# First attention with float32r operands in two row tiles, value products in halves, the first unit projected directly

## The chip, the core and the metric

The kernel runs on one core of a Trainium2 chip. The metric is the device time of one execution in microseconds (us), lower is better; the time of a kernel is the median of its runs.

## What is computed

Two transformer layers on x of shape (2, 1024, 128), in float32. The first layer's attention is the part that the change touches: sixteen heads of eight features, one key head and one value head shared by all of them, softmax over 1024 keys. After it come a mixture of experts, a second attention and a feed-forward, which stay as they are.

```python
def _L0_attn_ref(x, Wq, Wk, Wv):
    scale = 1.0 / np.sqrt(DK)                       # DK = 8, NH = 16
    q = (x @ Wq.T).reshape(B, S, NH, DK).transpose(0, 2, 1, 3)
    k = x @ Wk.T
    v = x @ Wv.T
    dist = jnp.einsum('bhqd,bkd->bhqk', q, k) * scale
    dist = jax.nn.softmax(dist, axis=-1)
    att = jnp.einsum('bhqk,bkd->bhqd', dist, v)
    return att.transpose(0, 2, 1, 3).reshape(B, S, DIM_V)
...
x = x + _L0_attn_ref(_layernorm(x, axis=-1), L0_attn_Wq, L0_attn_Wk, L0_attn_Wv)
x = x + _L0_ffn_ref(_layernorm(x, axis=-1), ...)
x = x + _L1_attn_ref(_layernorm(x, axis=-1), ...)
x = x + _L1_ffn_ref(_layernorm(x, axis=-1), ...)
```

## The kernel before

The tokens are cut into four chunks of 512. The first attention (`first_attention`) works in 16 units: a unit `u` is one chunk of queries (`u // 4`) times four heads. Keys are taken in eight tiles of 128 (`kt`) of the unit's batch entry.

For each unit three things are done. First the maxima: for each of 4 query tiles and 4 heads a row of 1024 scores is computed in two matmuls (`maximum`, line 360, into two pairs of banks in turn) and reduced by DVE (`reduce`, line 594). The negated maxima are cut into parts by GpSimd (`parts`, lines 682 to 688), transposed on PE (`negated`, line 390), copied by ACT (line 526) and sent by a DMA (`rows`, line 727) into extra rows of the query operand, so that a score matmul already subtracts the maximum. Then, for each key tile, four score matmuls (`scores`, line 373, keys by queries, in two banks in turn), four exponentials on ACT (line 519) and four float32 value products (`values`, line 380, each of two matmuls, in four column tiles of 32) that sum up in one bank. Last, ACT copies the sums out (line 532), PE transposes them (`outputs`, line 404), and DVE divides and adds them to x (`add_result`, lines 608 to 614).

To keep float32 precision, query and key are cut into three bfloat16 parts each. The operands hold all nine products of parts as rows: 9 x 8 features = 72 rows, 3 rows for the maximum, 96 with padding. The key operand is built by one projection with a stacked weight and by splits on ACT and DVE (`split`, `take_k_high`, `take_k_middle`). The query operand is built by splits on ACT, DVE and GpSimd (`low`, line 668), and by nine DMAs of 128 KB for each chunk (`copies`, line 723), each of which turns 128 partitions of 1 KB into 8 rows of 16 KB; GpSimd zeroes the padding first (`zeros`, line 673). All DMAs are issued by SP on one queue, in the order written there.

PE, ACT, DVE, GpSimd and SP each run a program of their own; semaphores order them. The order within an engine is written out by hand. In a unit, PE issues for each key tile: first score, two halves of a maximum, second score, the whole value block of the key tile before, third score, a half, fourth score, a half. A score waits until the exponential two before it has freed its bank. The maxima in a unit belong to the next unit and the one after it; before unit 0, PE computes those of unit 0 and the first four (`EARLY`) of unit 1. Units 1 to 14 run in hardware loops (`Fori`).

Before unit 0, all four chunks are normalised (`Norm`, lines 78 to 119), projected (lines 343 to 351) and cut. In the last unit the normalisation of the next stage runs in between (`next_norm`), and GpSimd begins to split the first expert weights (`gpsimd_weights`), which SP loads after the last `rows`.

Of the kernel before, what the change touches and what calls it, by code (L numbers as in the profile page):

```python
# [22 lines left out]
P = 128  # L23
# [3 lines left out]
CH = 512  # L27
# [10 lines left out]
UNITS = CHUNKS * GROUPS  # L38
STACK = 96
SCALE0 = float(1.0 / np.sqrt(DH0))  # L40

PRODUCTS0 = [(n // 3, n % 3) for n in range(9)]
MROW = DH0 * len(PRODUCTS0)

# [137 lines left out]
def build(nc, x_in, wq0, wk0, wv0, marks0, rw, rb, gate_w, up_w, down_w, wqk1, wv1, wo1, g1, wg2, wu2, wd2, out):  # L182
    ctx = ExitStack()
    with ctx:
# [3 lines left out]
        def sem(name):  # L188
# [7 lines left out]
            "parts": sb("parts", [P, 4, 3, CH], BF16),  # L196
        }
        x, xnT = b["x"], b["xnT"]
        ident, ident16 = b["ident"], sb("ident16", [P, P], BF16)
# [6 lines left out]

        arena = sb("arena", [STACK, UNITS * HG * CH], BF16)

# [33 lines left out]
        def router_products(pe, tiles):  # L242
# [3 lines left out]
            for t in tiles:  # L246
# [4 lines left out]
        first_attention(nc, ctx, sb_first, sem, b, norms, norm_banks, banks, pair_banks, arena, split,  # L251
                        router_products, w_up, s_exp_w, s_gu, probs, work, ident16,
                        s_x, s_w0, x_dram, wq0, wk0, wv0, marks0,
# [9 lines left out]

        y_sb = sb("y_sb", [P, PAIRS + 1, SEQ])
# [7 lines left out]
def first_attention(nc, ctx, sb, sem, b, norms, norm_banks, banks, pair_banks, arena, split_ops, router_products, w_up,  # L272
                    s_exp_w, s_gu, probs, work, ident16,
                    s_x, s_w0, x_dram, wq0, wk0, wv0, marks0, later_loads):
# [3 lines left out]
    q_op = arena[:, :].rearrange("r (u h n) -> r u h n", u=UNITS, h=HG)  # L278
    q_rows = arena[:, :].rearrange("r (c m) -> r c m", c=CHUNKS)
    k_op = sb("k_op", [STACK, TOKENS], BF16)  # L280
    v_op = sb("v_op", [P, TILES, 32])
    wq_sb, wk_sb, wv_sb = sb("wq0_sb", [P, P]), sb("wk0_sb", [P, STACK]), sb("wv0_sb", [P, DH0])


    k_marks = sb("k_marks", [STACK, 3])
    q_parts = b["parts"]
    k_high, k_middle = (sb(f"k_{n}", [STACK, CH], BF16) for n in ("high", "middle"))
    q_rest = work[:, 0:CH]
    k_rest = work[0:STACK, CH:2 * CH]
    tops = sb("tops", [P, UNITS, TPC, HG])  # L290
    zero = sb("zero", [P, TPC, HG])
    neg, neg_rest = sb("neg", [P, TPC, HG]), sb("neg_rest", [P, TPC, HG])
    neg_parts = sb("neg_parts", [P, TPC, 3, HG], BF16)
    neg_t = sb("neg_t", [3 * HG, CH], BF16)
    pv_sb = work[:, 2 * CH:3 * CH]
    recip = sb("recip", [P, TPC, HG])
# [1217 lines left out]
```

## Time and profile before

| | us |
|---|---|
| median of 3 runs | 1082.28 (1082.17 to 1083.49) |
| profiled execution, time | 1080.62 |
| profiled execution, span of the core | 1078.6 |
| PE busy / DVE busy / ACT busy / GpSimd busy | 975.4 / 666.3 / 596.6 / 93.8 |

In the views below, PE is the matmul side of TensorE and PEld its weight loads, DVE is VectorE, ACT ScalarE, POOL GpSimd, SP the engine that issues DMAs. An entry in square brackets is the idle time of the engine just before a row, and what ended it. The ends of matmuls are modelled, so starts are read rather than ends. The granted clock is a share of 2.4 GHz: 1.00 is 2.4 GHz, 0.50 is 1.2 GHz. A float32 matmul is two instructions.

### The profile page before, as it was taken

To read this page: it belongs to the slowest core of one execution; us is meant where nothing else is said; L and a number is where in the kernel's file an instruction comes from. 1 tells how busy PE (TensorE), PEld (TensorE's weight loads), DVE (VectorE), ACT (ScalarE), POOL (GpSimd) and SP (SyncE) were. 2 spreads that over 40 slices of the span, in tenths; PEclk is the share of its full clock that TensorE was granted. 3 is DMA by queue.
4 is the path that set the end of the run, shared out by engine and by line. 5 is a ranking of instruction groups with operands and counts; after the bars stand their busy time and mean duration, and the time that the engine had idled before them with its cause. 6 is when DMAs were issued, how large, how long until landed. Compare 5 with 4: busy or idle time off the path is not lost. (4 is left out here: it accounts for less than half of the span.)

```text
span 1078.6 us, 17107 instructions
## 1 busy us (share of the span) xinstructions
PE 975.4 (90%) x5144; PEld 434.2 (40%) x5144; DVE 666.3 (62%) x1146; ACT 596.6 (55%) x1016; POOL 93.8 (9%) x147
## 2 busy tenths in 40 slices
PE   3459999999999999978999995799899899989998
PEld 2202222222222222226888882233233363333386
DVE  6467787777878778665655573355456456545533
ACT  3116777777777777773222233467567527656631
POOL 5100000000000000030131302000000000000000
PEclk9658999999999999988999995799899899989999
DMA  2553000000000000012010107523242222400001
GB/s 57 61 65 38 1 0 0 0 1 2 1 1 0 1 0 1 2 30 67 16 29 15 29 1 87 65 32 45 33 49 32 32 32 33 55 7 0 0 1 40
DMA packets 31412, 25.91 MB, mean 24 GB/s; under 512 B 3536, under 2 KB 31120, under 8 KB 31376
## 3 DMA queue, kind: packets, MB, share of 16 engines
q1 hardware_dynamic: 31376, 25.44, 16.2%
q8 instruction: 22, 0.36, 0.1%
q14 instruction: 14, 0.11, 0.1%
HBM read 6.88 MB, written 1.05 MB: 7 GB/s over the span
## 5 line engine op out<-in xcount | busy, mean ns | idle before, releaser
L594 DVE TENSOR_REDUCE tops<-pair 128x1024 f32 (+1 forms) x256 | 303.8, 1220 | 80.5 <-PE pair L360 79.6
L519 ACT ACTIVATE probs<-bank 128x512 f32<-128x512 f32 x496 | 277.0, 596 | 101.3 <-PE bank L373 96.3
L1225 ACT ACTIVATE probs<-pair 128x1024 f32<-128x1024 f32 x192 | 151.2, 812 | 107.3 <-PE pair L1105 106.8
L373 PE MATMUL bank<-arena,k_op 96*128 (+1 forms) x496 | 191.5, 390 | 12.5 <-DMA arena<-neg_t 6.8
L360 PE MATMUL pair<-k_op,arena 96*128 96x512 bf16 x512 | 179.7, 397 | 20.2 <-DVE tops L594 10.4
L1121 PE MATMUL bank<-probs,v_sb 128*64 128x512 f32 (+3 forms) x768 | 169.5, 522 | 0.0
L380 PE MATMUL bank<-probs,v_op 128*32 128x512 f32 x1024 | 138.2, 612 | 3.6 <-ACT probs L519 2.4
L373 PEld LDWEIGHTS bank<-arena,k_op 96*128 96x128 bf16 x496 | 48.1, 97 | 193.0 <-ACT probs L519 144.2
L1317 DVE TENSOR_SCALAR probs<-probs 128x1024 f32<-128x1024 f32 (+3 forms) x160 | 86.4, 540 | 39.3 <-ACT probs L1225 37.7
L1105 PE MATMUL pair<-arena 96*128 (+4 forms) x384 | 98.6, 340 | 6.9 <-DMA arena<-parts 6.4
L798 PE MATMUL pair<-x_parts,w_parts 128*128 128x512 f32 x384 | 98.8, 407 | 4.1 <-DVE work L881 2.5
L853 ACT ACTIVATE work<-pair 128x512 f32<-128x512 f32 x64 | 38.1, 598 | 104.9 <-PE pair L798 104.9
L1312 DVE SCALAR_TENSOR_TENSOR probs<-probs,w_down 128x256 f32<-128x256 f32 x128 | 53.9, 421 | 60.2 <-ACT probs L1225 58.1
L798 PEld LDWEIGHTS pair<-x_parts,w_parts 128*128 128x128 f32 x384 | 71.2, 192 | 18.6 <-DVE work L881 2.9
L360 PEld LDWEIGHTS pair<-k_op,arena 96*128 (+1 forms) x512 | 45.6, 100 | 63.9 <-DVE tops L594 22.4
L881 DVE TENSOR_TENSOR work<-work,pair 128x512 f32<-128x512 f32 x64 | 43.6, 685 | 41.3 <-ACT work L853 41.3
L1105 PEld LDWEIGHTS pair<-arena 96*128 (+1 forms) x384 | 29.2, 100 | 97.5 <-issue 82.3
L1121 PEld LDWEIGHTS bank<-probs,v_sb 128*64 128x64 f32 x768 | 38.9, 137 | 63.8 <-issue 45.5
L809 PEld LDWEIGHTS bank<-w_down,work 128*128 128x128 f32 x512 | 62.1, 192 | 2.8 <-issue 0.4
L809 PE MATMUL bank<-w_down,work 128*128 128x128 f32 x512 | 62.3, 275 | 0.0
L1094 PE MATMUL bank<-wv_sb,xnT 128*128 (+1 forms) x256 | 41.8, 312 | 19.3 <-DMA arena<-parts 18.0
L1094 PEld LDWEIGHTS bank<-wv_sb,xnT 128*128 128x128 f32 x256 | 35.5, 214 | 38.7 <-issue 32.0
(139 smaller groups left out, 743.4 us busy)
## 6 DMA issues: line engine op xcount, KB each, us to landing
arena<-parts SPq DMA_DIRECT2D x132, 128.0 KB, 4.6
x<-x_in SPq DMA_DIRECT2D x4, 256.0 KB, 3.2
w_up<-gate_w SPq DMA_DIRECT2D x8, 128.0 KB, 2.0
w_up<-up_w SPq DMA_DIRECT2D x8, 128.0 KB, 2.2
w_down<-down_w SPq DMA_DIRECT2D x8, 128.0 KB, 2.2
out<-x SPq DMA_DIRECT2D x4, 256.0 KB, 2.3
w_down<-wqk SPq DMA_DIRECT2D x12, 64.0 KB, 4.6
wv_sb<-wv SPq DMA_DIRECT2D x1, 512.0 KB, 3.9
```

What stands on the lines that cost most here:

```text
L360: mm = nc.tensor.matmul(pair_banks[i % 2][:, half, :], q_op[:, u, h, P * t:P * (t + 1)], k_op[:, bt * SEQ + half * CH:bt * SEQ + (half + 1 ...
L373: nc.tensor.matmul(score_bank(u, h), k_op[:, bt * SEQ + P * kt:bt * SEQ + P * (kt + 1)], q_op[:, u, h, :], start=True, stop=True).then_inc ...
L380: mm = nc.tensor.matmul(banks[2][32 * h:32 * h + 32, :], v_op[:, bt * KT + kt, :], probs[:, 2 * (kt % 2) + h // 2, h % 2, :], start=(kt == ...
L519: nc.scalar.activation(probs[:, 2 * (kt % 2) + h // 2, h % 2, :], score_bank(u, h), ACT.Exp, scale=SCALE0).then_inc(s_exp, 1)
L594: nc.vector.tensor_reduce(tops[:, u, i // HG, i % HG:i % HG + 1], pair_banks[i % 2][:, :, :], axis=AX.XY, op=ALU.max).then_inc(s_red, 1)
L798: mm = nc.tensor.matmul(pair_banks[f][:, m, :], split.w[:, slot, wp, DFF0 * m + P * f:DFF0 * m + P * (f + 1)], split.x[:, xp, CH * c:CH * ...
L809: mm = nc.tensor.matmul(banks[c % 2][:, P * t:P * (t + 1)], hidden[:, c % 2, f, P * t:P * (t + 1)], w_down[:, slot, f, :], start=(f == 0), ...
L1094: mm = nc.tensor.matmul(banks[2][:, P * k:P * (k + 1)], xnT[:, col:col + P], wv_sb[:, bass.ds((g - PAIRS * bt) * P, P)], start=True, stop= ...
L1105: mm = nc.tensor.matmul(pair_banks[i % 2][:, h, q0:CH], qk_op[:, 1, head, P * kt:P * (kt + 1)], qk_op[:, 0, head, CH * c + q0:CH * (c + 1) ...
L1121: mm = nc.tensor.matmul(banks[c][DV1 * h:DV1 * (h + 1), q0:CH], v_sb[:, kt, DV1 * h:DV1 * (h + 1)], probs[:, i % 4, h, q0:CH], start=(kt = ...
L1225: nc.scalar.activation(probs[:, i % 4, :, q0:CH], pair_banks[i % 2][:, :, q0:CH], ACT.Square, bias=1.0, scale=0.25).then_inc(s_square, 1)
L1317: mm = nc.vector.tensor_scalar(tile[:, :, q0:CH], tile[:, :, q0:CH], 1.0, None, ALU.add)
```

## The change

The operands become float32r. Query and key are cut into two parts instead of three, and the four products of parts take 32 rows, with 2 rows for the maximum 34. Two copies of this layout stand in partitions 0 to 33 and 64 to 97 (two row tiles of 64): heads 0 and 1 of a unit lie in the first, heads 2 and 3 in the second, and the key operand is in both. Maxima go through the heads in the order 2, 0, 3, 1, so that a score and the half maximum behind it lie in different row tiles.

A value block is cut into two of 256 query columns. PE's order in a key tile becomes: score, half maximum, score, half maximum, half value block, and the same again.

The query operand of unit 0 (`q_first`) is projected directly with a stacked weight, as the key operand is. Chunk by chunk, the other units' operands come from eight DMAs of 128 KB, each of 64 partitions of 2 KB into 8 rows of 16 KB. Only chunks 0 and 1 are normalised, and only chunk 0's queries projected, before unit 0; the other tasks are put into units 0 to 5 (`MIDDLE`, `END`, `NORM_UNIT`). `EARLY` becomes 8. GpSimd cuts the negated maxima in two steps, and they travel by two DMAs. The zeroing of padding and DVE's negation go away. The expert weights are loaded after the rows of unit 0. The units are written out, without hardware loops.

```diff
-PRODUCTS0 = [(n // 3, n % 3) for n in range(9)]
+ROWS, SLOTS = 64, 2
+HALF_CH = CH // 2
+PRODUCTS0 = [(0, 0), (0, 1), (1, 0), (1, 1)]
 MROW = DH0 * len(PRODUCTS0)
+MARKS = 2
+KROWS = MROW + MARKS
...
+    q_op = sb("q_op", [P, UNITS, SLOTS, CH], F32R)
+    q_first = sb("q_first", [P, SLOTS, CH], F32R)
+    q_parts = sb("q_parts", [P, 2, 2, CH], F32R)
+    k_op = sb("k_op", [P, TOKENS], F32R)
...
+    EARLY = 8
+    ITEM_HEADS = (2, 0, 3, 1)
+    NORM_UNIT = {0: 2, 1: 3}
+    MIDDLE = {0: ("query", 1), 1: ("turn", 2), 2: ("turn", 3), 3: ("key", 2), 4: ("value", 1), 5: ("query", 3)}
+    END = {3: ("key", 3), 4: ("query", 2)}
...
+    def row_tile(h, rows):
+        return slice(ROWS * (h // SLOTS), ROWS * (h // SLOTS) + rows)
...
+            def maximum(n, half):
+                u, t, h = item(n)
+                if half == 0:
+                    if u == 0:
+                        pe.wait_ge(s_first, SLOTS)
+                    else:
+                        pe.wait_ge(s_copied[u // GROUPS], COPIES)
...
+                for h in range(HG):
+                    mm = nc.tensor.matmul(banks[2][32 * h:32 * h + 32, cols], v_op[:, tile, :],
+                                          probs[:, 2 * (kt % 2) + h // 2, h % 2, cols],
+                                          start=(kt == 0 and half == 0), stop=(kt == KT - 1 and half == 1))
...
                     if kt == 0:
-                        pe.wait_ge(s_ndma, 16 * (u + 1))
-                    for h in range(HG):
-                        scores(u, kt, h, bt)
-                        for n in ((0, 1), (), (2,), (3,))[h]:
-                            part_of_maximum(kt, n)
-                        if h == 1:
...
+                        pe.wait_ge(s_ndma, NDMA * (u + 1))
+                    scores(u, kt, 0)
+                    part_of_maximum(kt, 0)
+                    scores(u, kt, 1)
+                    part_of_maximum(kt, 1)
+                    part_of_values(kt, 0)
+                    scores(u, kt, 2)
+                    part_of_maximum(kt, 2)
+                    scores(u, kt, 3)
+                    part_of_maximum(kt, 3)
+                    part_of_values(kt, 1)
+                    if kt == 1 and u:
+                        outputs(u - 1)
+                    if kt == 3 and u in MIDDLE:
...
+                        perform(MIDDLE[u])
+                    if kt == 5 and not last:
...
+                        negated(u + 1)
+                    if kt == 7 and u in END:
+                        pe.wait_ge(s_ncopied, u + 2)
+                        perform(END[u])
...
+            project_k(0, banks[3])
+            project_first(0, banks[2])
+            project_k(1, banks[0])
+            pe.wait_ge(s_k, 1)
+            project_first(1, banks[3])
+            pe.wait_ge(s_first, 1)
+            project_q(0, banks[2])
+            project_v(0, banks[1])
+            for n in range(MAXES + 2):
+                for half in range(2):
+                    maximum(n, half)
+            negated(0)
+            for n in range(MAXES + 2, MAXES + EARLY):
...
+            for u in range(UNITS):
+                unit(u)
...
             def step(u):
+                for k in range(MAXES):
+                    n = MAXES * (u + 1) + EARLY + k
+                    if n < UNITS * MAXES:
+                        reduce(n)
+                    if k == 1 and u in NORM_UNIT:
+                        dve.wait_ge(s_x[NORM_UNIT[u]], 16)
+                        norm.statistics(dve, NORM_UNIT[u])
+                    if k == 2 and u - 1 in END:
+                        perform(END[u - 1])
+                    if k == 5 and u:
+                        add_result(u - 1)
+                    if k == 7 and u in NORM_UNIT:
+                        norm.normalise(dve, NORM_UNIT[u])
+                    if k == 10 and u in MIDDLE:
+                        perform(MIDDLE[u])
...
             def copies(c):
-                sp.wait_ge(s_zeroed, c + 1)
                 sp.wait_ge(s_qlo, c + 1)
-                for n, (part, _) in enumerate(PRODUCTS0):
-                    sp.dma_start(q_rows[DH0 * n:DH0 * (n + 1), c, :], q_parts[:, c % 2, part, :]).then_inc(s_copied[c % 2], 16)
+                for r in range(P // ROWS):
+                    for n, (part, _) in enumerate(PRODUCTS0):
+                        first = ROWS * r + DH0 * n
+                        sp.dma_start(q_op[first:first + DH0, GROUPS * c:GROUPS * (c + 1), :, :].rearrange("d u s n -> d (u s n)").bitcast(F32),
+                                     q_parts[ROWS * r:ROWS * (r + 1), c % 2, part, :].bitcast(F32)).then_inc(s_copied[c], 16)
...
+                for n in range(MARKS):
+                    target = q_first[MROW + n:P:ROWS, :, :] if u == 0 else q_op[MROW + n:P:ROWS, u, :, :]
+                    sp.dma_start(target.bitcast(F32), neg_t[HG * n:HG * (n + 1), :].bitcast(F32)).then_inc(s_ndma, 16)
...
             copies(0)
-            copies(1)
-            copies(2)
             rows(0)
-            copies(3)
-            with sp.Fori(1, UNITS) as u:
-                rows(u)
-            sp.wait_ge(s_ndma, 16 * UNITS)
             for dst, src, signal in later_loads:
                 sp.dma_start(dst, src).then_inc(signal, 16)
+            for u in range(1, UNITS):
+                if u == 1:
+                    copies(1)
+                if u == 6:
+                    copies(2)
+                    copies(3)
+                rows(u)
```

## Rows read from the trace of the kernel before

**Rows 1.** The page, its first line.

```profile
span 1078.6 us, 17107 instructions
```

**Rows 2.** The timeline of the prologue: start, us, engine, line, operation.

```profile
5.60 4.20 DVE L91 TENSOR_SCALAR xn<-x,mv,rstd 128x128 f32<-128x128 f32 x4 [0.78 <-ACT rstd L104]
...
14.29 1.91 PE L343 MATMUL bank<-xnT,wk_sb 128*96 128x512 f32 x2
...
20.52 40.96 SPq L723 DMA_DIRECT2D arena<-parts  x27
...
43.65 0.60 ACT L502 ACTIVATE parts<-bank 128x512 bf16<-128x512 f32 x1 [10.93 <-DMA arena<-parts]
...
78.85 0.61 PE L373 MATMUL bank<-arena,k_op 96*128 96x512 bf16 x1 [3.01 <-DMA arena<-neg_t]
```

**Rows 3.** The timeline of the last unit.

```profile
457.39 0.59 PE L373 MATMUL bank<-arena,k_op 96*128 96x512 bf16 x2 [0.86 <-DMA arena<-neg_t]
...
464.00 4.42 DVE L91 TENSOR_SCALAR xn<-x,mv,rstd 128x128 f32<-128x128 f32 x4 [10.15 <-ACT rstd L104]
...
484.49 1.06 PE L380 MATMUL bank<-probs,v_op 128*32 128x512 f32 x8 [0.96 <-ACT probs L519]
```

**Rows 4.** The timeline, DVE alone: the end of two units' maxima.

```profile
201.82 0.18 DVE L601 TENSOR_SCALAR neg<-tops 128x16 f32 x1
...
402.73 0.17 DVE L601 TENSOR_SCALAR neg<-tops 128x16 f32 x1
```

**Rows 5.** Busy time in 25 us of units: engines, granted clock, DMA share, GB/s.

```profile
105.00:130.00 25.00, 24.50 (x140) 7.06 (x136) 19.73 (x21) 18.70 (x34) 0.88 (x4) 1.00 0.00 1
```

**Rows 6.** The timeline of a key tile, and of the end of a unit.

```profile
395.13 0.39 PE L373 MATMUL bank<-arena,k_op 96*128 x1
...
395.84 0.38 PE L373 MATMUL bank<-arena,k_op 96*128 x1
...
396.15 1.07 PE L380 MATMUL bank<-probs,v_op 128*32 128x512 f32 x8
...
397.15 0.39 PE L373 MATMUL bank<-arena,k_op 96*128 x1
...
397.58 2.32 ACT L519 ACTIVATE probs<-bank 128x512 f32<-128x512 f32 x4 [0.72 <-PE bank L373]
...
398.23 0.39 PE L373 MATMUL bank<-arena,k_op 96*128 x1
398.32 2.35 DVE L594 TENSOR_REDUCE tops<-pair 128x1024 f32 x2 [0.75 <-PE pair L360]
...
404.71 0.59 ACT L526 ACTIVATE neg_t<-bank 12x512 bf16<-12x512 bf16 x1
...
405.43 0.75 SPq L727 DMA_DIRECT2D arena<-neg_t  x1
...
407.83 0.39 PE L373 MATMUL bank<-arena,k_op 96*128 x1 [0.30 <-DMA arena<-neg_t]
```

**Rows 7.** Two stretches with copies in flight: PE's busy time, granted clock, DMA share, GB/s.

```profile
43.65:75.50 31.85, 21.18 (x55) 0.61 0.57 68
84.00:86.00 2.00, 2.00 (x10) 0.50 0.56 57
```

**Rows 8.** The timeline in the expert stage: a burst of float32r matmuls.

```profile
519.67 3.00 PE L798 MATMUL pair<-x_parts,w_parts 128*128 128x512 f32 x12
```

**Rows 9.** Weight loads by line: shapes, count, busy us, mean ns, idle before.

```profile
L798 PEld LDWEIGHTS pair<-x_parts,w_parts 128*128 128x128 f32 x384 | 71.2, 192 | 18.6 <-DVE work L881 2.9 <-issue 1.7
...
L373 PEld LDWEIGHTS bank<-arena,k_op 96*128 96x128 bf16 x496 | 48.1, 97 | 193.0 <-ACT probs L519 144.2 <-issue 20.0 <-DMA arena<-neg_t 5.7
```

**Rows 10.** The timeline at the start of unit 0.

```profile
79.25 1.06 PE L360 MATMUL pair<-k_op,arena 96*128 96x512 bf16 x2
...
84.10 1.94 PE L380 MATMUL bank<-probs,v_op 128*32 128x512 f32 x8
```

**Rows 11.** The tile of the twelve weight loads of the second attention.

```profile
DMA to landing us min/median/max: 3.7/4.6/12.9
```

More of the change, by code:

```diff
@@ L261, in build @@
         first_layer.close()
+        b["parts"] = sb("parts", [P, 4, 3, CH], BF16)
+        arena = sb("arena", [STACK, 2 * H1 * SEQ], BF16)
         y_sb = sb("y_sb", [P, PAIRS + 1, SEQ])
@@ L355, in maximum, with project_first @@
-            def maximum(u, i, half, bt):
-                t, h = i // HG, i % HG
-                if half == 0 and not (isinstance(u, int) and u == 0 and i < 2):
-                    pe.wait_ge(s_red, u * MAXES + i - 1)
-                mm = nc.tensor.matmul(pair_banks[i % 2][:, half, :], q_op[:, u, h, P * t:P * (t + 1)],
-                                      k_op[:, bt * SEQ + half * CH:bt * SEQ + (half + 1) * CH], start=True, stop=True)
+            def project_first(s, bank):
+                nc.tensor.matmul(bank[:, :], wq_first[:, s, :], xnT[:, 0:CH], start=True, stop=True).then_inc(s_fproj, 1)
@@ new lines, in project_q, with project_v @@
+            def project_q(c, bank):
+                pe.wait_ge(norm.done, c + 1)
+                nc.tensor.matmul(bank[:, :], wq_sb[:], xnT[:, CH * c:CH * (c + 1)],
+                                 start=True, stop=True).then_inc(s_qproj, 1)
+            def project_v(bt, bank):
+                pe.wait_ge(norm.done, 2 * bt + 2)
+                for k in range(KT):
+                    t = KT * bt + k
+                    mm = nc.tensor.matmul(bank[:, DH0 * k:DH0 * (k + 1)], xnT[:, P * t:P * (t + 1)], wv_sb[:], start=True, stop=True)
+                mm.then_inc(s_vproj, 1)
@@ L484, in _ @@
-            unit(UNITS - 1, 1, None, None)
-            values(UNITS - 1, KT - 1, 1)
+            pe.wait_ge(s_w0, 80)
+            project_k(0, banks[3])
[8 more added lines that the diff above has]
+                for half in range(2):
+                    maximum(n, half)
@@ new lines, in _ @@
+            for c in range(2):
+                dve.wait_ge(s_x[c], 16)
+                norm.statistics(dve, c)
+            for c in range(2):
+                norm.normalise(dve, c)
+            dve.wait_ge(s_w0, 80)
+            split_k(0, banks[3])
+            split_first(0, banks[2])
+            split_k(1, banks[0])
+            split_first(1, banks[3])
+            reduce(0)
+            split_q(0, banks[2])
+            for n in range(1, MAXES + EARLY):
+                reduce(n)
+            for u in range(UNITS - 1):
+                step(u)
@@ L698, in _ @@
             pool.wait_ge(s_const, 4)
[L699 removed]
             nc.gpsimd.memset(v_op[:, :, DH0:DH0 + 1], 1.0).then_inc(s_const, 1)
+            nc.gpsimd.memset(b["one"][:], 1.0).then_inc(s_const, 1)
             pool.wait_ge(s_const, 6)
[L702 to L711 removed]
+            for u in range(UNITS):
                 parts(u)
```

471 lines of the change are left out of this document (211 added, 260 removed).

## The prediction

> **What bounds the kernel now.** I read the page first: one core, 1078.6 us of span [rows 1]. The change touches only the first of four stages, so the next view was the timeline, to find where that stage begins and ends: its first score matmul starts at 78.85 us [rows 2], its last block of value products at 484.49 [rows 3]. That is a prologue of 79 us, then sixteen units up to about 485.5. Two rows of the same operation eight units apart give (402.73 - 201.82) / 8 = 25.11 us for one unit [rows 4].
>
> In a unit no engine is full: in 25 us DVE is busy 19.7 and ACT 18.7; TensorE's 24.5 are modelled spans, at full clock [rows 5]. What binds is the order of the work, and one key tile shows it [rows 6]. From one first score matmul to the next pass 3.10 us (395.13 to 398.23); I use 3.05, which leaves 0.7 of a unit for its end. ACT does four exponentials in 2.32 us and has idled 0.72 before them, because the third score matmul (397.15) stands behind the whole value block (396.15) and ACT starts 0.43 us after that matmul. DVE needs 2.35 us for its two reductions. So no order can bring a key tile much below 2.4 us.
>
> In the prologue the waits on copies are what the eye should catch: the first copies are issued at 20.52, and ACT still waits for them at 43.65 [rows 2].
>
> **The prologue.** Out go the third parts, GpSimd's zeroing of the operand, and the need of copies before the first unit: its query rows come straight out of a projection. The first normalise took 4.20 us for four short operations while GpSimd was zeroing [rows 2]; without that I take 1.1. Two chunks are then normalised by about 8.3 us and turned by 9.4. A projection of two passes took 1.91 us at the lower clock level [rows 2]; five of them, with the splits between and the value tiles, end near 18. Sixteen reductions at 1.18 (2.35 / 2) [rows 6] and one split end near 38. Ahead of unit 0 the code then puts eight maxima of unit 1, and these need the copies of chunk 0, issued near 20.5. Price of one 128 KB copy: the queue moved 68 GB/s while copies were piled up and 57 with one chunk's nine alone [rows 7], so 1.9 to 2.3 us. Eight and the latency are 17 to 20 us, and land at 38 to 41. Six more reductions are due before the first score: it starts at 45.5 to 49; I take 47.5. **Gain 78.85 - 47.5 = 31.3 us.** What moved is not free: chunks 2 and 3 are now normalised, turned and projected inside units 0 to 5, eight tasks of about an operation of 0.5 to 1 us on each of three engines. They could hide in idle time (0) or cost 12 us; I charge 2.3 us in unit 0 and 6 in units 1 to 5.
>
> **The unit.** The scores and maxima get float32r operands. Twelve matmuls of that kind took 3.00 us [rows 8], which is (3.00 - 0.39) / 11 = 0.237 apart, weight loads included; bf16 ones start 0.22 apart. So a column costs the same. A weight load takes 192 ns instead of 97 [rows 9]; where it can't run ahead, behind a wait or a value block, that adds 0.10. A value block takes 1.00 from its start to the next score; at the lower clock level it lasted 1.94 [rows 10] instead of 1.07, so 0.87 of it scale with the clock and about 0.13 don't. Half a block is then 0.57, and two halves cost 0.14 more than one. Going into a block costs too: from the score at 395.84 to the block at 396.15 are 0.31, against 0.22 between like matmuls, so 0.09, now twice.
>
> The Trainium skill speaks against the change at this point: TensorEngine Tiling (Array Packing), section "Key Properties", says that changing the tiling mode drains the engine. The two gaps agree in kind. The page gives no duration, so the sum goes by the gaps.
>
> Now a key tile, from the end T of a fourth exponential. The next tile's second score starts at T + 0.07 (as 398.23 after 398.16) and 0.10 for its load; the maximum beside it, in the other row tile, ends at T + 0.6. Half block from T + 0.69 to T + 1.26; third score, load, 0.43 to ACT: T + 1.7. Two exponentials of 0.58 end at T + 2.86. The other half block ends near T + 2.57, and its score reaches ACT at T + 3.05, a bubble that the next two exponentials take in. So 2.8 to 2.9; I take 2.83. Bounds: 2.6 if the loads hide and the switches are cheap, 3.1 if the two row tiles run one after the other. No row here has row tiles; the nearest is the value block, whose eight matmuls of 0.43 streaming each end in 1.07 because four column tiles work at once. So I take overlap.
>
> At a unit's end the negated maxima travel by two DMAs where there was one. The old one took from 405.30 (404.71 + 0.59) to the score at 407.83, 2.53 us, and the score waited 0.30 for it [rows 6]. A second issue of 0.75 is uncovered: the boundary grows from 0.7 to about 1.55. GpSimd's two steps instead of four, and one DVE operation less, lie off the path and count nothing. **Unit: 8 x 2.83 + 1.55 = 24.2 us**, 0.9 less than before; bounds 22.5 and 26.
>
> **The copies that move between units.** SP issues the copies of chunk 1 ahead of the rows of unit 1, and those of chunks 2 and 3 ahead of the rows of unit 6, all on one queue. That a transfer there waits for those ahead of it is in the trace: the twelve weight loads issued among copies in the later stage land after 3.7 to 12.9 us [rows 11]. In unit 0 the split of chunk 1 is ready 20.3 us after the unit's start; copies 16 + 1.5, rows 1.0: unit 1 can start at 39, where unit 0 ends at 28.8. **Stall 10.2 us.** In unit 5 chunk 2 is ready at 5 us, its copies land at 22.5, chunk 3's at 38.5, the rows of unit 6 at 39.7; unit 5 ends at 25.5. **Stall 14.2 us.** Behind the waiting score on PE stand all maxima and value blocks, so DVE and ACT stop too. After such a pause, as at the start of unit 0, PE works at 1.2 GHz (granted clock 0.50) [rows 7]: a key tile there is eight matmuls 0.43 apart and 1.94 [rows 10], 5.4 us; in the new order I reckon 3.9, and charge 2.3 us for each of three starts. Bounds of a copy: 1.0 us if it went by packets (2 KB now, 1 KB before), 1.9 to 2.3 by bytes. I take 2.0.
>
> The Trainium skill's SBUF — State Buffer, "Door 1: The DMA port swizzle", says that eight neighbouring partitions reach only two ports, of 27 GB/s each; by that a copy is an estimated 2.4 us whatever its packets, and the sum some 12 us worse. The 57 GB/s are near it, the 68 are above it.
>
> **The last unit** ran from 457.39 to 485.5, 28.1 us, with a normalise of 4.42 us while GpSimd split weights [rows 3]. Those weights are now loaded early and split in unit 14: I take 24 (bounds 22 and 28).
>
> **Sum, against the profiled execution** (1078.6 us span, 1080.6 us time): start 47.5; unit 0 24.2 + 2.3 + 2.3 = 28.8; stall 10.2; units 1 to 5 121 + 6 + 2.3 = 129.3; stall 14.2; units 6 to 14 217.8 + 2.3 = 220.1; last 24. Together 474.1, against 485.5: 11.4 less, 1069.2. The median of the runs lies 1.7 above that execution: **1071 us**.
>
> **The rivals.**
> *A copy goes by its packets*, 1.0 us: start 46, stalls 2 and 4 us, and 20 us better, about 1050; with units of 22.5 as well, 1030. For it: half the packets, twice their size. Against: with equal packets the rate changed only with the pile-up.
> *The row tiles run one after the other and the doubled switches bite* (slower than before): units of 26 us, 14 x 1.8 = 25 us more, 1096. It decides from 25.0 us for a unit, where 14 x 0.8 eats the gain. For it: longer weight loads, two more switches in a key tile. Against: the value block does overlap its tiles.
> *The clock stays at 1.2 GHz in the units*, since 34 rows leave most of the array idle: 3.9 us for a key tile, 33 for a unit, over 1180. Against: it rose during unit 0 under a PE that was busy throughout.
> *The first unit doesn't start early*: the eight maxima ahead of it wait for copies slower than I think; a start at 60 gives 1083.
>
> **How the numbers follow.** Forecast 0.38, copies by packets 0.30, serial tiles 0.20, low clock 0.07, late start 0.05. Within 0.2% (about 2 us, what a measurement of this kernel can tell from no change) lie 0.03 of the forecast, 0.01 of serial tiles, 0.02 of the late start. Slower: 0.02, 0.19, 0.07 and 0.03: 0.31. Same 0.06, faster 0.63. The range leaves out the low clock and the coincidence of all bad bounds: 1030 to 1104. The forecast's own range is 1056 to 1084.
>
> **What would show it.** Right: a first score at 46 to 49 us; key tiles of 2.8 us with ACT's idle well under 0.72; PE waiting over 8 us for the rows of units 1 and 6. Wrong: units 1 and 6 starting without a wait (faster copies); matmuls of different row tiles 0.22 apart or more (no overlap); a granted clock of 0.50 past the first key tiles.

## The result: 1642.9 us, half as long again

The changed kernel takes **1642.88 us** (median of 4 runs, 1638.44 to 1647.02) where the kernel before, run beside it, took 1082.22. The ratio is 1.517, with a 95% interval from 1.512 to 1.521. The prediction was 1071 us with a range of 1030 to 1104. So the forecast missed both the sign and the size.

The page of the kernel after, its lines for the clock and for the costliest groups (line, engine, operation, shapes, count, busy us, mean ns, idle before it and who ended it):

```profile
span 1645.3 us, 17607 instructions
...
PEclk7555555555555555555555555599987999999999
...
L644 DVE TENSOR_REDUCE tops<-pair 128x1 f32<-128x1024 f32 x256 | 312.5, 1224 | 646.0 <-PE pair L377 646.0
...
L377 PE MATMUL pair<-k_op,q_op 32*128 32x512 f32 x480 | 374.2, 785 | 2.0 <-DMA q_op<-q_parts 1.2
```

The span grew by 566.7 us, from 1078.6 [rows 1], and the first attention alone accounts for that: its last value blocks start at 1049 us, where the last one started at 484.49 [rows 3]. DVE and ACT do the same work as before and wait for TensorE. The granted clock stands at 0.50, which is 1.2 GHz, from the second slice of the page to the end of the stage. Before, it was 1.00 in the units [rows 5].

A hundred microseconds in the middle of the units (busy time of PE, PEld, DVE, ACT and POOL, then granted clock, DMA share, GB/s), and the ACT rows that end two units' maxima:

```profile
500.00:600.00 100.00, 100.00 (x313) 35.06 (x312) 31.29 (x29) 31.98 (x54) 0.47 (x2) 0.50 0.00 1
...
887.87 0.57 ACT L567 ACTIVATE neg_t<-bank 8x512 fp32r<-8x512 f32 x1
...
952.16 0.57 ACT L567 ACTIVATE neg_t<-bank 8x512 fp32r<-8x512 f32 x1
```

One unit takes 952.16 - 887.87 = 64.29 us, where it took 25.11 [rows 4] and the prediction had 24.2. PE is "busy" for all 100 us and yet starts 313 instructions; before, a quarter of that time held 140 [rows 5]. The timeline of half a key tile shows why (PE and its weight loads; L391 is a score, L377 a half maximum, L400 half a value block):

```profile
507.17 0.28 PEld L391 LDWEIGHTS bank<-q_op,k_op 34*128 34x128 f32 x1 [0.81 <-issue]
507.18 0.79 PE L391 MATMUL bank<-q_op,k_op 34*128 34x512 f32 x1
507.90 0.28 PEld L377 LDWEIGHTS pair<-k_op,q_op 32*128 32x128 f32 x1 [0.44 <-issue]
507.90 0.79 PE L377 MATMUL pair<-k_op,q_op 32*128 32x512 f32 x1
...
508.62 0.79 PE L391 MATMUL bank<-q_op,k_op 34*128 34x512 f32 x1
...
511.07 0.79 PE L391 MATMUL bank<-q_op,k_op 34*128 34x512 f32 x1
```

Each score and each half maximum starts 0.72 us after the one ahead of it: 0.28 for its weight load, and 0.44, the load's idle time ("0.44 <-issue"), in which the columns of the matmul ahead go through before the next load begins. Nothing overlaps, although score and maximum lie in different row tiles. Half a key tile is 511.07 - 507.18 = 3.89 us, a key tile 7.8, where the prediction had 2.83. Two things are wrong at once: no overlap, and the lower clock level.

### The profile page after: what moved, and what is told of

It reads as the page before. It is cut to its first block and busy times, and to the rows that moved or that the text cites. A ratio compares the mean times of both kernels' runs of the same rounds, so it can differ in the third digit from the quotient of the medians.

```text
span 1645.3 us, 17607 instructions
## 1 busy us (share of the span) xinstructions
PE 1589.6 (97%) x6172; PEld 682.4 (41%) x6172; DVE 660.9 (40%) x1128; ACT 614.9 (37%) x1008; POOL 68.3 (4%) x106
## 5 line engine op out<-in xcount | busy, mean ns | idle before, releaser
L644 DVE TENSOR_REDUCE tops<-pair 128x1 f32<-128x1024 f32 x256 | 312.5, 1224 | 646.0 <-PE pair L377 646.0
L560 ACT ACTIVATE probs<-bank 128x512 f32<-128x512 f32 x496 | 294.4, 597 | 653.5 <-PE bank L391 651.7
L377 PE MATMUL pair<-k_op,q_op 32*128 32x512 f32 x480 | 374.2, 785 | 2.0 <-DMA q_op<-q_parts 1.2
L391 PE MATMUL bank<-q_op,k_op 34*128 34x512 f32 x464 | 361.7, 786 | 0.0
L400 PE MATMUL bank<-probs,v_op 128*32 128x256 f32 x2048 | 276.4, 634 | 0.0
L391 PEld LDWEIGHTS bank<-q_op,k_op 34*128 34x128 f32 x464 | 130.9, 286 | 269.5 <-issue 166.2
L377 PEld LDWEIGHTS pair<-k_op,q_op 32*128 32x128 f32 x480 | 134.3, 282 | 209.5 <-issue 207.6
L400 PEld LDWEIGHTS bank<-probs,v_op 128*32 128x32 f32 x2048 | 51.7, 140 | 117.3 <-ACT probs L560 95.1
```

The costliest lines, as they stand in the source:

```text
L377: mm = nc.tensor.matmul(pair_banks[n % 2][:, half, :], query_rows(u, h, MROW)[:, P * t:P * (t + 1)], k_op[row_tile(h, MROW), first_key:fir ...
L391: nc.tensor.matmul(score_bank(u, h), k_op[row_tile(h, KROWS), key:key + P], query_rows(u, h, KROWS), start=True, stop=True).then_inc(s_sc, 1)
L400: mm = nc.tensor.matmul(banks[2][32 * h:32 * h + 32, cols], v_op[:, tile, :], probs[:, 2 * (kt % 2) + h // 2, h % 2, cols], start=(kt == 0 ...
L560: nc.scalar.activation(probs[:, 2 * (kt % 2) + h // 2, h % 2, :], score_bank(u, h), ACT.Exp, scale=SCALE0 / COPIES0).then_inc(s_exp, 1)
L644: nc.vector.tensor_reduce(tops[:, u, t, h:h + 1], pair_banks[n % 2][:, :, :], axis=AX.XY, op=ALU.max).then_inc(s_red, 1)
```

## Experiments

### Which of the two, and why

Three theories stood at the start. **T1**: the maxima on 32 rows and the scores on 34 rows belong to different tilings of the array, and each change between them empties TensorE. **T2**: the two row tiles, or float32r, never overlap. **T3**: the clock is low because few rows of the array work. The diffs below show the lines that decide.

**Maxima on 34 rows too.** GpSimd zeroes the two rows of the mark in the query operand first, so that the maxima stay what they were.

```diff
+    nc.gpsimd.memset(q_op[ROWS * r + MROW:ROWS * r + KROWS, GROUPS * c:GROUPS * (c + 1), :, :]
+                     .rearrange("d u s n -> d (u s n)").bitcast(F32), 0.0).then_inc(s_zeroed, 1)
...
-    mm = nc.tensor.matmul(pair_banks[n % 2][:, half, :], query_rows(u, h, MROW)[:, P * t:P * (t + 1)],
-                          k_op[row_tile(h, MROW), first_key:first_key + CH], start=True, stop=True)
+    mm = nc.tensor.matmul(pair_banks[n % 2][:, half, :], query_rows(u, h, KROWS)[:, P * t:P * (t + 1)],
+                          k_op[row_tile(h, KROWS), first_key:first_key + CH], start=True, stop=True)
```

> The maxima use 34 rows like the scores; the two extra query rows are zeroed by GpSimd first, so the result is unchanged. Theory 1 (a 32-row matmul and a 34-row matmul are different tilings of the array; at each change TensorE empties and loads weights with nothing over them, 0.72 us a matmul, and these gaps also hold the clock at 1.2 GHz): score and maximum come under 0.45 us apart, the granted clock in the units returns to 1.00, a key tile takes 2.7 to 3.1 us instead of 7.8, the whole 1040 to 1100 us. Theory 2 (row tiles of float32r can't overlap loads or each other, whatever their rows): 0.72 us and about 1640 us as before. Theory 3 (the clock is low because few rows of the array work): the matmuls come closer together, but the clock stays at 0.50; key tile 3.9 to 4.6 us, whole 1190 to 1260 us.

It took 1236.51 us, 406 less than the changed kernel. The timeline (PE; L393 score, L379 half maximum), two windows in the units, and the ACT rows of two units:

```profile
302.00 0.79 PE L393 MATMUL bank<-q_op,k_op 34*128 34x512 f32 x1
302.00 0.79 PE L379 MATMUL pair<-k_op,q_op 34*128 34x512 f32 x1
302.59 0.62 PE L393 MATMUL bank<-q_op,k_op 34*128 34x512 f32 x1
...
304.16 0.79 PE L393 MATMUL bank<-q_op,k_op 34*128 34x512 f32 x1
...
91.00:184.00 93.00, 93.00 (x508) 32.29 (x508) 52.48 (x61) 47.27 (x89) 0.97 (x4) 0.50 0.00 1
400.00:600.00 200.00, 200.00 (x1082) 67.26 (x1086) 104.39 (x105) 100.56 (x186) 12.48 (x20) 0.50 0.01 1
...
452.17 0.57 ACT L569 ACTIVATE neg_t<-bank 8x512 fp32r<-8x512 f32 x1
488.73 0.57 ACT L569 ACTIVATE neg_t<-bank 8x512 fp32r<-8x512 f32 x1
```

Score and half maximum now start in the same hundredth of a microsecond. At the same low clock half a key tile is 2.16 us instead of 3.89, and a unit 36.56 instead of 64.29. T2 falls, and T1 stands for the tiling: the first half of the question is answered by two rows of the operand. T1's forecast that the clock would return with the overlap missed; the time is the one that T3 had.

The clock is not simply low here. It was 1.00 in three stretches of the units (67 to 80 us, 187 to 213 and 234 to 261), each of which began within 4 us of the start of a projection on 128 rows. It fell in the waits of TensorE for the rows of units 1 and 6, and once behind the value projection. After the first wait TensorE was busy throughout and the clock stayed at 0.50 for 93 us, up to the key projection at 184.46; after the second it stayed there to the end of the units.

**Scores on 32 rows**, the other way round: the two rows of the negated maximum are left out, so the exponentials are taken without subtracting it.

```diff
-    nc.tensor.matmul(score_bank(u, h), k_op[row_tile(h, KROWS), key:key + P], query_rows(u, h, KROWS),
+    nc.tensor.matmul(score_bank(u, h), k_op[row_tile(h, MROW), key:key + P], query_rows(u, h, MROW),
                      start=True, stop=True).then_inc(s_sc, 1)
```

> The scores use 32 rows like the maxima: the two rows of the maximum are not multiplied in, so the exponentials are taken without subtracting the maximum (mathematically the same softmax). Theory 1: as in the run with 34 rows in both, 1040 to 1100 us, with the first score at 48 us. Theory 2: about 1640 us. Theory 3: clock 0.50, 1190 to 1260 us.

It took 1241.26 us. A score and a half maximum:

```profile
302.67 0.79 PE L391 MATMUL bank<-q_op,k_op 32*128 32x512 f32 x1
302.68 0.79 PE L377 MATMUL pair<-k_op,q_op 32*128 32x512 f32 x1
```

32 with 32 overlaps as 34 with 34 does.

**bf16 operands, 32 and 34 rows kept.** Query and key parts are stored in bf16, which loses their precision.

```diff
-    q_op = sb("q_op", [P, UNITS, SLOTS, CH], F32R)
+    q_op = sb("q_op", [P, UNITS, SLOTS, CH], BF16)
...
-    k_op = sb("k_op", [P, TOKENS], F32R)
+    k_op = sb("k_op", [P, TOKENS], BF16)
```

> The changed kernel with its score operands in bfloat16 (two parts, so the products lose precision), 32-row maxima and 34-row scores kept. Theory 1: still one after the other; a weight load of about 0.10 to 0.14 us uncovered instead of 0.28, so 0.53 to 0.57 us a matmul at 1.2 GHz, key tile 6.1 to 6.6 us, whole 1420 to 1500 us; at 2.4 GHz it would be 0.32, key tile 4.0, whole 1190. Theory 2 with the data type as cause: matmuls under 0.25 us apart, 1040 to 1100 us.

It took 1465.98 us. Score and half maximum are still in single file (PE; L391 score, L377 half maximum). Below them stand such a pair and a window from the time when the clock was up, and the window behind it:

```profile
499.65 0.60 PE L391 MATMUL bank<-q_op,k_op 34*128 34x512 bf16 x1
500.19 0.60 PE L377 MATMUL pair<-k_op,q_op 32*128 32x512 bf16 x1
...
263.17 0.39 PE L391 MATMUL bank<-q_op,k_op 34*128 34x512 bf16 x1
263.49 0.38 PE L377 MATMUL pair<-k_op,q_op 32*128 32x512 bf16 x1
...
262.00:264.00 2.00, 2.00 (x14) 0.58 (x13) 1.23 (x1) 1.35 (x3) 0.00 (x0) 1.00 0.00 0
266.00:284.00 18.00, 18.00 (x67) 3.94 (x66) 7.53 (x9) 6.72 (x12) 0.00 (x0) 0.50 0.00 1
```

They start 0.54 apart instead of 0.72. The operand's type sets what a change of tiling costs, not whether it costs. Behind a key projection on 128 rows at 259.21 the clock rose to 1.00; score and half maximum stayed in single file, 0.32 apart, and after some 4 us the clock was back at 0.50.

**All 64 rows of a row tile**, in scores and maxima, the 30 further rows of the query operand zeroed. The sums stay the same; only the number of rows that the matmuls address changes.

```diff
-    mm = nc.tensor.matmul(pair_banks[n % 2][:, half, :], query_rows(u, h, MROW)[:, P * t:P * (t + 1)],
-                          k_op[row_tile(h, MROW), first_key:first_key + CH], start=True, stop=True)
+    mm = nc.tensor.matmul(pair_banks[n % 2][:, half, :], query_rows(u, h, ROWS)[:, P * t:P * (t + 1)],
+                          k_op[row_tile(h, ROWS), first_key:first_key + CH], start=True, stop=True)
...
-    nc.tensor.matmul(score_bank(u, h), k_op[row_tile(h, KROWS), key:key + P], query_rows(u, h, KROWS),
+    nc.tensor.matmul(score_bank(u, h), k_op[row_tile(h, ROWS), key:key + P], query_rows(u, h, ROWS),
                      start=True, stop=True).then_inc(s_sc, 1)
```

> Scores and maxima both use all 64 rows of their tile, the 30 extra rows zero in both operands, so the result is unchanged. Theory 1: same time as with 34 rows in both, within 1%. Theory 3: if the rows in use decide the clock, the granted clock in the units is higher here than with 34 rows, by at least 0.1, and the time lower by 50 us or more. Theory 2: about 1640 us.

It took 1053.39 us, and the clock is back. Two windows in the units, scores and blocks of one key tile, and the two rows at which units 1 and 6 began (their idle time in brackets):

```profile
92.00:105.00 13.00, 13.00 (x120) 5.89 (x116) 11.87 (x17) 9.91 (x21) 0.50 (x2) 1.00 0.01 1
300.00:400.00 100.00, 99.03 (x874) 43.67 (x872) 86.29 (x82) 78.83 (x149) 1.89 (x8) 1.00 0.01 2
...
308.14 0.50 PE L393 MATMUL bank<-q_op,k_op 64*128 64x512 f32 x1
308.14 0.50 PE L379 MATMUL pair<-k_op,q_op 64*128 64x512 f32 x1
308.48 0.39 PE L393 MATMUL bank<-q_op,k_op 64*128 64x512 f32 x1
...
308.80 0.64 PE L402 MATMUL bank<-probs,v_op 128*32 128x256 f32 x8
309.37 0.50 PE L393 MATMUL bank<-q_op,k_op 64*128 64x512 f32 x1
...
310.81 0.49 PE L393 MATMUL bank<-q_op,k_op 64*128 64x512 f32 x1
...
85.46 0.79 PE L393 MATMUL bank<-q_op,k_op 64*128 64x512 f32 x1 [13.06 <-DMA q_op<-neg_t]
...
228.40 0.79 PE L393 MATMUL bank<-q_op,k_op 64*128 64x512 f32 x1 [16.95 <-DMA q_op<-neg_t]
```

Nothing else than the rows differs from the 34-row kernel above, zeros included. Here too the clock fell in the waits for the rows of units 1 and 6, and that is where the two part: with scores, maxima and value blocks alone it was back at 1.00 within 7 us (first score at 85.46, 1.00 from 92 us on), where on 34 rows it had stayed at 0.50. From 240 us on the units run at 1.00 to the last. In further executions the same kernel gave 1055.89 us (1051.54 to 1056.73), a ratio of 0.974 to the kernel before (0.972 to 0.977).

> The kernel of e3_rows_64 once more, timed for an interval beside the others on the same chip: 1053 us within 0.3%, about 2.6% under the kernel before. The theory that 64 rows bring both the overlap and the clock back stands if it repeats; if it was one lucky execution it comes out nearer to 1082.

### The stalls and the half value blocks

With 64 rows the waits that the prediction had put on units 1 and 6 stand in the trace. **Rows ahead of the copies** takes them away by order alone.

```diff
     for u in range(1, UNITS):
+        rows(u)
         if u == 1:
             copies(1)
-        if u == 6:
-            copies(2)
-            copies(3)
-        rows(u)
+        if u in (5, 6):
+            copies(u - 3)
```

> All 64 rows of a row tile in scores and half maxima, as in e3, and in SyncE's program each unit's row transfers now stand ahead of the copies: rows(1) before copies(1), copies(2) right after rows(5), copies(3) right after rows(6). Theory A (the stalls that the prediction put on units 1 and 6 are there, and they are rows waiting in the queue behind copies): in e3 TensorE waited 13.1 us for the rows of unit 1 and 17.0 us for those of unit 6, and the two units took 38.7 and 41.1 us from one negated row copy to the next where others take 23.0 to 24.2; both stalls go, 15 + 18 = 33 us, so 1053.4 - 33 = about 1020 us, with units 1 and 6 at 23 to 25 us. Rival B (the copies load the DMA queue so that any row transfer is late, or the maxima of units 8 and 12 now wait for copies): the waits turn up elsewhere, 1040 to 1053 us.

It took **1019.81 us** (1018.77 to 1021.88), a ratio of 0.943 to the kernel before (0.942 to 0.945), the best of all kernels here. Theory A holds: 1055.9 - 1019.8 = 36 us was the price of the order, and 33 of it lie in the two units that waited, 38.74 us and 41.08 from one negated row copy to the next, now 23.66 and 23.19. A window over almost all units, and two ends of maxima:

```profile
62.00:432.00 370.00, 363.94 (x3138) 161.40 (x3136) 301.84 (x344) 286.82 (x546) 17.01 (x38) 1.00 0.08 11
...
332.73 0.57 ACT L569 ACTIVATE neg_t<-bank 8x512 fp32r<-8x512 f32 x1
355.73 0.57 ACT L569 ACTIVATE neg_t<-bank 8x512 fp32r<-8x512 f32 x1
```

**Whole value blocks** in that kernel, four matmuls of 512 columns after the second score:

```diff
-    part_of_values(kt, 0)
+    part_of_values(kt)
     scores(u, kt, 2)
     part_of_maximum(kt, 2)
     scores(u, kt, 3)
     part_of_maximum(kt, 3)
-    part_of_values(kt, 1)
```

> As the kernel with 64 rows and rows ahead, but a key tile's values are again one block of four matmuls of 512 columns after the second score (the blocks of 256 columns undone). In e3 each extra change from scores to values costs nothing that can be seen at 2.4 GHz (a half key tile of 1.24 us is two pairs 0.33 apart and eight value matmuls 0.57), so the theory says that the halves only spread work over the waits for exponentials: with one block the two scores after it have only the maxima to cover the exponentials of 0.60 us, 0.1 to 0.3 us more for each of 120 key tiles, 10 to 35 us slower than with halves. Rival (each change of tiling costs, as the prediction's 0.14 + 0.09 us for a further block would have it): whole blocks are faster by 0.1 to 0.2 us a key tile, 13 to 30 us.

It took 1045.99 us (1044.97 to 1046.91): the halves are worth 26 us. A window of its units, and a score behind a block (its idle time in brackets):

```profile
300.00:400.00 100.00, 88.61 (x552) 34.30 (x544) 81.03 (x77) 72.49 (x137) 1.89 (x8) 1.00 0.01 2
...
307.93 0.49 PE L393 MATMUL bank<-q_op,k_op 64*128 64x512 f32 x1 [0.45 <-ACT probs L558]
```

PE is busy 88.6 of 100 us at the same clock, where it was 99.0 with halves. A unit takes 24.9 us instead of 23.0: the scores behind a whole block wait for exponentials that nothing covers.

### What the clock does with 34 rows

**Scores on 34 rows, maxima on 64**, rows ahead.

```diff
-    nc.tensor.matmul(score_bank(u, h), k_op[row_tile(h, ROWS), key:key + P], query_rows(u, h, ROWS),
+    nc.tensor.matmul(score_bank(u, h), k_op[row_tile(h, KROWS), key:key + P], query_rows(u, h, KROWS),
                      start=True, stop=True).then_inc(s_sc, 1)
```

> As e5_rows64_rows_ahead, but the scores use 34 rows again and the half maxima alone use 64. Both stay in one tiling, so the overlap should stay: pairs 0.33 us apart at the high clock, 0.58 at the low one. Theory T3 (the low clock comes from few rows of the array in use): with rows between those of e1 and those of e5 the clock lies between them, 1020 to 1200 us, nearer to one end if the clock is a matter of a threshold. Rival (the clock in e1 fell at the waits for copies and never came back, whatever the rows): as e5, 1020 us, since rows ahead take the waits away.

It took 1040.61 us. Two matmuls side by side, and windows in the units and in the last unit, where no maxima are left:

```profile
389.20 0.49 PE L393 MATMUL bank<-q_op,k_op 34*128 34x512 f32 x1
389.20 0.49 PE L379 MATMUL pair<-k_op,q_op 64*128 64x512 f32 x1
...
370.00:390.00 20.00, 19.74 (x176) 8.84 (x176) 17.21 (x17) 15.59 (x30) 0.48 (x2) 1.00 0.01 2
...
400.00:410.00 10.00, 10.00 (x49) 3.30 (x45) 0.00 (x0) 4.86 (x10) 6.20 (x6) 0.50 0.01 2
```

34 rows beside 64 overlap, so it is not that the two numbers differ: 32 stands on one side of a border, 34 and 64 on the other. In this execution the clock held 1.00 as long as the maxima on 64 rows ran, and fell to 0.50 some 6 us after the last of them started (393.57), with scores and values alone. It had risen at 61.5, ahead of the first projection inside a unit (62.74). The units are those of the kernel with 64 rows throughout, and the 21 us more are in the main the last units at 0.50: rows between those of the two kernels did not give a clock between theirs.

**34 rows in both, rows ahead**: against the kernel just above, the maxima go back to 34 rows too, and GpSimd zeroes 2 rows again instead of 32. This tells "34 rows" from "the waits for copies".

```diff
-    mm = nc.tensor.matmul(pair_banks[n % 2][:, half, :], query_rows(u, h, ROWS)[:, P * t:P * (t + 1)],
-                          k_op[row_tile(h, ROWS), first_key:first_key + CH], start=True, stop=True)
+    mm = nc.tensor.matmul(pair_banks[n % 2][:, half, :], query_rows(u, h, KROWS)[:, P * t:P * (t + 1)],
+                          k_op[row_tile(h, KROWS), first_key:first_key + CH], start=True, stop=True)
```

> As e1_maxima_34 (34 rows in scores and in half maxima), with each unit's rows ahead of the copies as in e5, so that TensorE has no long wait between units. One difference from e5: 34 rows instead of 64 with zeros. Theory T3 (rows in use hold the clock down): granted clock 0.50 in most units, unit 36.5 us as in e1's late units, 1180 to 1240 us. Rival (the waits for copies put the clock down in e1, and then it stays): clock 1.00, unit 23 us, 1020 us.

It took 1182.07 us, and neither theory as put had it. The two PE rows beside which the clock changed, and the windows between:

```profile
64.25 2.08 PE L356 MATMUL bank<-xnT,wq_sb 128*128 128x512 f32 x2
...
162.23 1.95 PE L363 MATMUL bank<-wv_sb,xnT 128*128 128x8 f32 x16
...
100.00:160.00 60.00, 58.80 (x501) 25.91 (x500) 50.50 (x48) 45.95 (x87) 0.95 (x4) 1.00 0.01 2
180.00:400.00 220.00, 220.00 (x1192) 73.28 (x1188) 121.18 (x115) 109.61 (x203) 2.86 (x12) 0.50 0.08 11
```

Up to 160 us the units ran at 1.00 on 34 rows, 23.7 us each. Behind the value projection of unit 4, a block of narrow matmuls, the clock fell, and the units stayed at 0.50 and 36.6 us to the end. With 64 rows and the copies first it had fallen behind the same block too (0.83 in the window from 170 to 180 us), and came back within 5 us; with 64 rows and rows ahead it did not fall there at all (1.00 from 62 to 432 us in the window above).

**The value projection spread** over key tile 3 of unit 4, two of its eight tiles of values in each of four parts, with 34 and with 64 rows:

```diff
     part_of_maximum(kt, 0)
+    part_of_projection(kt, 0)
...
     part_of_maximum(kt, 3)
+    part_of_projection(kt, 3)
```

> As e9_rows34_rows_ahead, but the sixteen narrow matmuls of the value projection in unit 4, one block of 1.95 us there, are spread in four parts over the fourth key tile (about 0.49 us after each of its half maxima). In e9 the units of 34 rows ran at a clock of 1.00 until that block (162.23), at 0.50 from about 165.5 on, and never came back; the rise before it came with the query projection on 128 rows at 64.25. Theory T4 (34 rows can hold the clock but not raise it from 0.50; that block lets it fall): clock 1.00 past 165 us, unit 23 to 24 us, 1015 to 1060 us in all if nothing else lets it fall, otherwise the clock falls at another place that the windows will show. T3 as first put (34 rows can't be at the high clock for long): the clock falls all the same within a few units, 1150 to 1185 us.

> As e5_rows64_rows_ahead with the same spread of the value projection. In e5 the unit with that block took 26.1 us from one negated row copy to the next where its neighbours take 23.1 to 24.2 (the clock fell behind the block and came back after some 4 us). T4: 1 to 3 us less than e5, 1016 to 1019 us. Rival (the block's own length is the price, the clock has no part): same as e5, 1020 us.

With 34 rows it took 1100.13 us, and not for the reason expected. Its windows, and the PE row between them:

```profile
80.00:260.00 180.00, 179.90 (x948) 63.33 (x950) 97.30 (x104) 87.80 (x165) 1.91 (x8) 0.50 0.08 11
265.00:475.00 210.00, 207.13 (x1812) 91.35 (x1808) 180.04 (x179) 165.04 (x311) 6.94 (x21) 1.00 0.05 8
...
260.66 1.87 PE L356 MATMUL bank<-xnT,wq_sb 128*128 128x512 f32 x2
```

This time the units began low, and the clock rose behind a query projection on 128 rows. Two others (63.20 and 240.32) and two key projections had left it low earlier in the same execution. On 34 rows it then stayed at 1.00 to the end of the units. With 64 rows the spread cost 5 us, 1024.67 (1024.27 to 1027.88) against 1019.8: TensorE waited 0.85 us for DVE ahead of the first part, the clock fell among the parts, and the unit took 30.1 us instead of 26.1. T4's gain did not come, and could not: its expectation took it that the clock had fallen behind the undivided block in the kernel with rows ahead, but there the granted clock is 1.00 throughout. That fall belongs to the kernel with the copies first; what the undivided block costs with rows ahead is its own 1.89 us (158.26 to the next score at 160.15) and what the tasks beside it take.

**The 34-row kernel once more, timed:**

> The kernel of e9_rows34_rows_ahead once more (34 rows, rows ahead of the copies), timed in five rounds. In e9 its units ran at a granted clock of 1.00 up to 165 us and at 0.50 afterwards; in e10, whose units have the same matmuls, they ran at 0.50 up to about 260 us and at 1.00 afterwards. Theory T5 (with 34 rows a unit keeps whichever of the two levels it is at, and small differences of timing at the tasks between decide which): the single executions differ by tens of us, somewhere between 1020 (all high) and 1240 (all low), far outside the 0.3% in which executions of the other kernels lie. Rival T4 (each time the same events raise and lower it): all executions within 0.5% of 1182 us, and the clock falls behind the value projection again.

Six executions took 1030.04, 1181.57, 1182.20, 1182.63, 1184.59 and 1200.63 us; the kernel before, on the same chip, stayed between 1078.5 and 1084.8. The kernel is the same, to the letter, as the one that took 1182.07 above. Two windows of the first execution, behind the value projection at 161.25:

```profile
170.00:180.00 10.00, 10.00 (x58) 3.35 (x60) 5.17 (x5) 5.21 (x11) 0.00 (x0) 0.50 0.01 2
190.00:410.00 220.00, 217.13 (x1895) 95.54 (x1894) 187.25 (x188) 171.99 (x323) 8.47 (x24) 1.00 0.09 12
```

Here the clock fell behind the same block and came back behind a query projection at 180.60. Its last unit, with scores and values alone, stayed at 1.00, where that of the kernel with maxima on 64 rows had fallen. So T5 holds, if not as widely as it was put: four of the six lie within 0.3% of 1182 us, and in both executions with a trace the clock fell behind the value projection, as T4 had it; what differed was the query projection behind, at 181.50 without a rise and at 180.60 with one. On 34 rows a unit keeps the level that it is at. In these two traces each rise inside the units comes within 4 us of the start of a query projection on 128 rows, and each fall behind the narrow block. But not every such projection raises it, and why not is open. The time of this kernel can't be given by a median. The other kernels with 32 or 34 rows in both ran once each, so nothing is known of their spread.

## Why the prediction was wrong, point by point

**The step that failed: "the maximum beside it, in the other row tile".** The prediction bounded the overlap by the nearest row, the value block [rows 10], and took it. That row was the wrong kind of neighbour: its matmuls all have one shape, and so never change the tiling. Scores and half maxima alternate, with 34 rows and 32. The runs put 34 with 34, 32 with 32 and 34 with 64 side by side, and 34 behind 32 in single file at 0.72 us (1.2 GHz). The rows that disagree with each other stood in the diff, as two constants; no row of the trace before could show it, since its scores and maxima both have 96.

At this place the prediction drew on the Trainium skill, TensorEngine Tiling (Array Packing), "Key Properties" (a change of the tiling mode drains the engine), but for the value blocks alone. The Trainium skill's section "Tiling Modes" on the same page lists row tiles of 64 and of 32 rows as different configurations, and of the two 34 rows fit only the first. The runs agree. Their price for the changes is 64.29 - 36.56 = 27.7 us for a unit at 1.2 GHz. The prediction had 2.83 us for a key tile with overlap and 3.1 at worst; with both failures the key tile measured 7.78.

**The second step that failed: the clock.** The rival "the clock stays at 1.2 GHz" named the rows as the cause, which the runs bear out in part (on 34 rows the clock is kept, not raised), and had nearly the right price, 33 us for a unit and over 1180 us; the 34-row kernel gave 36.6 and mostly about 1182. It got 0.07, on the ground that the clock "rose during unit 0". It rose there on 96 rows, and nothing said that 34 would do the same. And it stood as an alternative to the serial tiles, while both came together: 27.7 of the unit's 64.3 us are lost to the changes of tiling, 36.56 - 23.0 = 13.5 to the clock, and 23.0 are left. Fifteen such units make some 620 us, and 1642.9 - 1019.8 is 623. Whether the mixed kernel would hold 1.00 if its clock were once raised is open for float32r: in the traced execution it was 0.50 from 20 to 1049 us, and the other three have nearly the same mean (0.665 to 0.669). With bf16 operands it was raised once, and fell again within some 4 us, where 34 rows in both held it for 96 us (68 to 164).

**The rival "serial tiles"** had the place but not the size: 1096 came from a unit of 26 us, with 3.1 us for a key tile. At 1.2 GHz the key tile grew from 4.32 us to 7.78, because all eight matmuls of it are hit, each by its load and its columns.

**What held**, with the two failures mended (the kernel with 64 rows, which keeps the order of the copies):

- First score at 47.5 predicted, 48.50 measured in the kernel after (47.50 with 64 rows), within 45.5 to 49. Its rows in the timeline of PE, with the wait for chunk 0's copies, issued at 19.23:

```profile
38.43 1.41 PE L377 MATMUL pair<-k_op,q_op 32*128 32x512 f32 x4 [1.19 <-DMA q_op<-q_parts]
...
48.50 0.79 PE L391 MATMUL bank<-q_first,k_op 34*128 34x512 f32 x1
```

- Copies by bytes: eight from issue to use in 19.2 us (38.43 - 19.23), 17 to 20 predicted. Packets of twice the size bought nothing, and the rival "copies by packets", at 0.30, is out.
- Stalls of 10.2 and 14.2 predicted, 13.1 and 17.0 measured, and with the slow start behind them 33 us (predicted 29.0 with two restarts of 2.3). In the changed kernel itself they are absent, because units of 64 us hide any copy.
- A unit of 24.2 predicted, 23.0 measured, within 22.5 to 26. The part that was mis-sized is the key tile, 2.67 (308.14 to 310.81) where the sum had 2.83; eight of these make the whole difference. The half block of 0.57 came as predicted (308.80 to 309.37). The 0.09 for going into a block, charged twice, was not there: the block starts 0.32 after the pair ahead of it, and that pair 0.34 after the one ahead of it. The halves save 24.9 - 23.0 = 1.9 us a unit, about what the sum took off eight key tiles, 8 x (3.05 - 2.83) = 1.8.
- Moved tasks of 6 us in units 1 to 5 predicted; with rows ahead the five take 122.8 us, from the end of unit 1's maxima (71.13) to that of unit 6's (193.90), 7.8 us more than five of 23.0.
- The last unit, 24 predicted, 23.7 measured (first score at 437.52, first matmul behind its values at 461.22).

The stage ends at 461.2 us in the first run of that kernel; the prediction's sum said 474.1. With overlap and clock in place the sum was 13 us too high, on the safe side. The prediction was not wrong in its many small terms; it was wrong in one word, "overlap", and in one chance. That the sum comes so near once both are mended is in part luck: fourteen units were charged some 17 us too much, stalls and moved tasks some 6 too little.

## What to carry to other kernels

Before matmuls of different kinds are interleaved in row tiles, compare the row counts they address: if one fits a 32-row tile and the next needs a 64-row one, every alternation pays for its load and its columns in full (0.72 us a matmul here, at 1.2 GHz), and padding the smaller with zeros to the same tiling cost nothing that showed in a unit. When a change cuts the rows a matmul uses, treat the granted clock as a quantity to be forecast, not inherited, and combine it with the other rivals instead of setting it beside them. Transfers that the next step needs at once go ahead of bulk copies on a shared queue: here that order was worth 36 us, more than the shorter prologue (78.85 - 48.50 = 30 us).

## What was not expected of the hardware

- On 34 rows of each row tile the same program ran its units at either level of the clock, 23.0 to 23.7 us or 36.6 for a unit, for hundreds of microseconds and with PE busy throughout; six executions lay between 1030 and 1201 us. On 64 rows, 30 of them zeros, with rows ahead, five executions lay between 1018.8 and 1021.9, and their mean granted clock between 0.949 and 0.956.
- Zeros count: what brought the clock back, within 7 us of the wait for unit 1's rows, were rows that add nothing to the sums; without them it stayed down for 93 us behind that wait, with TensorE busy throughout.
- A change between 32 and 34 rows sets matmuls 0.72 us apart at 1.2 GHz with float32r and 0.54 with bf16, where in one tiling a whole pair goes every 0.59.
